# Three key tiles a turn in a similarity stage, and queries and keys scattered in two column halves

## The edit

The similarity stage takes three steps a turn instead of two, with six buffers for the squares instead of five. The scatter is split into two column halves, blocks 0 to 3 and blocks 4 to 6: the first is issued as soon as 8 of the 14 parts are there, with twice the number of transfers in all. A preload of ScalarE's table at the start of the attention block is left out.

```diff
-        NSM = 5
+        NSM = 6
...
-                for n in range(0, NSIM + 2, 2):
-                    if n < NSIM:
-                        pe_sims(pe, n)
-                        pe_sims(pe, n + 1)
-                    if n >= 2:
-                        pe_y(pe, n - 2)
-                        pe_y(pe, n - 1)
+                for n in range(0, NSIM + TURN, TURN):
+                    for m in range(n, min(n + TURN, NSIM)):
+                        pe_sims(pe, m)
+                    for m in range(max(n - TURN, 0), min(n, NSIM)):
+                        pe_y(pe, m)
...
+            SCATTERED = [(0, 4), (4, NQC)]
...
-            def scatter(queue, dst, k, src, landed):
+            def scatter(queue, dst, k, src, cols, landed):
                 for h in range(HEADS):
-                    queue.dma_start(dst[SCORE_ROWS * k:SCORE_ROWS * (k + 1), h, :],
-                                    src[SCORE_ROWS * h:SCORE_ROWS * (h + 1), :]).then_inc(landed, 16)
+                    queue.dma_start(dst[SCORE_ROWS * k:SCORE_ROWS * (k + 1), h, cols],
+                                    src[SCORE_ROWS * h:SCORE_ROWS * (h + 1), cols]).then_inc(landed, 16)
...
                     pool.tensor_tensor(LO4[u % 2][:, cols], F4[:, u % 4, :], HI4[u % 2][:, cols], ALU.subtract).then_inc(low_ready, 1)
-                pool.wait_ge(low_ready, 2 * NQC)
-                for dst, k, src in ((KB, 1, LO4[1]), (QB, 2, LO4[0])):
-                    scatter(pool, dst, k, src, low_landed)
+                    for first, end in SCATTERED:
+                        if u + 1 == 2 * end:
+                            pool.wait_ge(low_ready, 2 * end)
+                            for dst, k, src in ((KB, 1, LO4[1]), (QB, 2, LO4[0])):
+                                scatter(pool, dst, k, src, slice(QC * first, QC * end), low_landed)
...
-                sp.wait_ge(qk_hi, 2 * NQC)
-                for dst, k, src in ((QB, 0, Q4), (KB, 0, K4), (QB, 1, Q4), (KB, 2, K4)):
-                    scatter(sp, dst, k, src, high_landed)
+                for first, end in SCATTERED:
+                    cols = slice(QC * first, QC * end)
+                    sp.wait_ge(qk_hi, 2 * end)
+                    for dst, k, src in ((QB, 0, Q4), (KB, 0, K4), (QB, 1, Q4), (KB, 2, K4)):
+                        scatter(sp, dst, k, src, cols, high_landed)
...
-                pe.wait_ge(high_landed, 16 * 4 * HEADS)
-                pe.wait_ge(low_landed, 16 * 2 * HEADS)
+                pe.wait_ge(high_landed, 16 * 4 * HEADS * len(SCATTERED))
+                pe.wait_ge(low_landed, 16 * 2 * HEADS * len(SCATTERED))
...
-                act.preload_act_table_set(LN_EXP)
```

More of the change, by code:

```diff
@@ L395, in build @@
             NSIM = NCH * KT
-            assert NSIM % 2 == 0
+            TURN = 3
+            assert TURN <= SIM_SLOTS and 2 * TURN <= SQ_SLOTS
             def pe_sims(pe, n):
```

## The computation

```
x = x + conv(groupnorm(x))          # similarity: t = x W;  y = relu(xn xn^T)^2 t
t = tokens(x)                       # 3136 tokens of 64 channels
t = t + block(ln(t))                # ffn, attention (4 heads of 16, relative bias), conv over tokens, ffn
t = t + experts(ln(t))              # 16 experts, the best 2 by a softmax gate
```

## Where the time went without the edit

| what | before |
|---|---|
| median of 3 runs | 979.61 us (979.19 to 980.27) |
| profiled execution, its time | 982.83 us |
| profiled execution, span of the slowest core | 980.9 us |
| busy in the span: TensorE, VectorE, ScalarE, GpSimd | 91%, 72%, 66%, 14% |
| TensorE's wait for the squares from 68.97 us | 3.88 us |
| DMA share, 250 to 255 us | 1.03 |
| VectorE's preparation in the attention block | 260.53 to 262.51 us |
| TensorE's granted clock, 255 to 260, 260 to 275, 280 to 290 us | 0.94, 0.50, 1.00 |

### One profiled run, no edit

The page is one execution under the profiler, slowest core; times in us unless marked ns, Lnnn a source line. Parts: engine busy times, 40 slices in busy tenths (PEclk is TensorE's granted clock), DMA queues, the critical chain, the costliest instruction groups (busy, mean ns, idle before and its releaser), DMA issues. The chain is left out here.

```text
span 980.9 us, 19570 instructions; the slowest of 8 cores (971.3 to 980.9 us)
## 1 busy us (share of the span) xinstructions
PE 892.9 (91%) x7992; PEld 328.9 (34%) x7992; DVE 702.8 (72%) x997; ACT 649.7 (66%) x1267; POOL 136.8 (14%) x128
## 2 busy tenths in 40 slices
PE   4989999898598998998999999999898998899998
PEld 3433333333333332222222222223244433333333
DVE  2676777647699898998988989840069647877775
ACT  3545655775345768888888887899963476566654
POOL 0597000006000000000000000000100001334433
PEclk9998999998789999999999999999998998999999
DMA  8000000001700000000000000000000000000000
GB/s 205 2 1 1 1 1 1 0 1 26 172 1 2 1 3 1 1 2 1 2 2 1 1 2 1 2 2 2 2 0 1 1 1 1 1 11 6 6 6 10
DMA packets 10393, 11.91 MB, mean 12 GB/s; under 512 B 7904, under 2 KB 8736, under 8 KB 10144
## 3 DMA queue, kind: packets, MB, share of 16 engines
q1 hardware_dynamic: 9632, 8.41, 3.8%
q0 software_dynamic: 384, 1.61, 0.7%
q10 hardware_dynamic: 288, 0.66, 0.3%
HBM read 5.05 MB, written 0.80 MB: 6 GB/s over the span
## 5 line engine op out<-in xcount | busy, mean ns | idle before, releaser
L1058 ACT ACTIVATE PR<-ps 128x512 f32<-128x512 f32 (+2 forms) x700 | 333.5, 637 | 96.8 <-PE ps L1020 93.5
L743 DVE TENSOR_REDUCE pmx<-ps 128x2 f32<-128x896 f32 x343 | 356.2, 1086 | 50.1 <-PE ps L731 47.1
L1020 PE MATMUL ps<-QB,KB 98*32 98x512 f16 (+2 forms) x2800 | 202.4, 360 | 20.6 <-DMA KB<-G 8.6
L990 PE MATMUL ps<-PR,V 128*32 128x512 f32 (+2 forms) x1400 | 165.6, 547 | 1.1 <-ACT PR L1058 1.1
L452 DVE TENSOR_TENSOR PR<-PR 128x784 f32<-128x784 f32 x100 | 100.2, 1042 | 40.9 <-ACT PR L534 40.8
L534 ACT ACTIVATE PR<-ps 128x784 f32<-128x784 f32 x100 | 77.6, 823 | 61.5 <-PE ps L407 61.1
L1020 PEld LDWEIGHTS ps<-QB,KB 98*32 98x32 f16 x2800 | 62.1, 95 | 164.5 <-ACT PR L1058 101.7
L731 PE MATMUL ps<-G,hall 64*128 64x448 f16 x560 | 92.4, 360 | 11.4 <-DVE pmx L743 11.3
L1265 ACT ACTIVATE PR<-ps 128x448 f32<-128x448 f32 x112 | 61.1, 547 | 51.2 <-PE ps L1215 50.3
L1296 DVE TENSOR_TENSOR PR<-PR,ps 128x448 f32<-128x448 f32 x112 | 69.3, 621 | 33.1 <-ACT PR L1265 33.1
L426 PE MATMUL ps<-PR,V 128*64 128x392 f32 x400 | 79.2, 515 | 4.7 <-DVE PR L452 4.6
(11 more groups left out here) (223 smaller groups left out, 894.7 us busy)
## 6 DMA issues: line engine op xcount, KB each, us to landing
QB<-Z SPq DMA_DIRECT2D x8, 196.0 KB, 6.6
KB<-G SPq DMA_DIRECT2D x8, 196.0 KB, 8.2
KB<-in_w_e SPq DMA_DIRECT2D x2, 512.0 KB, 8.7
xt<-in_x SPq DMA_DIRECT2D x2, 392.0 KB, 6.8
KB<-XHL POOLq DMA_DIRECT2D x4, 196.0 KB, 6.7
QB<-XHL POOLq DMA_DIRECT2D x4, 196.0 KB, 9.5
out<-V SPq DMA_DIRECT2D x7, 112.0 KB, 2.0
tab<-in_tables ACTq DMA_DIRECT2D x1, 576.0 KB, 4.2
```

The source lines that it names most:

```text
L743: dve.tensor_reduce(pmx[:, 2 * n:2 * n + 2, kc:kc + 1], ps[:, 3 + 2 * (g % 2):5 + 2 * (g % 2), 0:QC], AX.X, ALU.max).then_inc(max_read[g % ...
L990: mm = pe.matmul(ps[32 * h:32 * h + 32, 7, 0:w], V[:, k, 32 * h:32 * h + 32], PR[:, k % PV_SLOTS, h, 0:w], start=(k == 0), stop=(k == KT - 1))
L1020: mm = pe.matmul(ps[KEY_TILE * q:KEY_TILE * (q + 1), score_bank(i, n), 0:AWIDTHS[i]], KB[0:MROW + 2, h, keys], QB[0:MROW + 2, h, chunk(i)] ...
L1058: act.activation(PR[:, j % PV_SLOTS, h, 0:AWIDTHS[i]], ps[:, score_bank(i, n), 0:AWIDTHS[i]], ACT.Exp).then_inc(exp_ready, 1)
```

## Forecast, written ahead of the run

TensorE was taken to pace the similarity stage, DMA bytes the wait before the scores, VectorE the attention. Savings of 4 (pace) + 1 (hidden wait) + 5 (scatter) + 1 (clock) = 11 us gave 968.5 us, range 964.5 to 973.5.

## Timing with the edit

The kernel now needs 1.5% less time.

| what | before | after |
|---|---|---|
| median | 979.40 us (4 runs) | 965.44 us (4 runs), 964.14 us of the three undisturbed |
| ratio, 95% interval | | 0.9847 (0.9821 to 0.9874) |
| profiled execution, its time and the span of its slowest core | 982.83, 980.9 us | 966.75, 965.0 us |

The account below looks back on a forecast made before the run.

Parts of the forecast that it names:

- Pace of the turn: Similarity stage: a turn of three takes about 3.72 us, 1.24 a tile instead of 1.28; 4 us less over 100 tiles.
- of the 3.88 us for which TensorE waits … I take 1 us as hidden: Similarity stage at 69 us, while GpSimd splits expert weights: the squares' longer lead over the outputs hides 1 us.
- Scatter, priced at 5 us earlier: End of projection stage: first half issued 7.2 us earlier, scores start near 261 us instead of 266.37, 5 us earlier.
- The allowance of 2 us for more and shorter transfers: Scatter at the end of the projection stage: twice as many, shorter packets cost 2 us.
- VectorE's preparation in the new block capped the gain: Start of attention: VectorE's preparation ends at 262.51 us, which caps the earlier scatter's gain at about 5 us.
- VectorE bounds the whole attention behind: Attention stage behind the first scores: VectorE, not TensorE, bounds it; no separate size given.
- The granted clock of 0.50 behind the long wait may partly return: 1 us: Behind the long wait for the scatters before the scores: the granted clock of 0.50 partly returns, 1 us gained.
- The table load left out, priced at nothing: Start of the attention block: ScalarE's table load falls into time that nobody waits for; no gain or loss.
- The danger named: Projections: doubled transfers double their time, GpSimd's issuing holds projections back; scores start at 280 us, kernel about 988; slower 0.03.

## Review

### Why the prediction was right in its direction and too small

The kernel became 15.0 us faster (ratio 0.9847), where 11.1 were forecast. The main cause is the similarity stage: three tiles a turn shorten it by 9.25 us, from 141.28 to 132.03, and the earlier scatter gives the attention stage another 5.7 us. With the turn of three alone the kernel took 9.8 us less, with the scatter alone 5.9 us less. Of the 3.9 us by which the forecast fell short, 3.6 to 3.7 lie in one term, the hold-up of the squares; pace and scatter gave 0.6 and 0.7 more than priced, and the 1 us for the clock did not show.

- **Pace of the turn, priced at 4 us: right, if 0.6 us low.** A turn of two tiles took 2.56 us and each further tile adds 1.16, so 0.24 us of a turn are fixed and are now paid once for three tiles instead of two. With GpSimd's long instructions cut up, so that nothing else disturbs the stage, two tiles a turn took 134.34 us and three took 129.75: 4.6 us. The Trainium skill, in "TensorEngine Tiling (Array Packing)", Key Properties, says that changing the tiling mode drains TensorE. The fixed 0.24 us a turn agree with that (the bursts change between 64 rows and 64 columns), though no run here changes the mode alone.

- **The step that failed: "of the 3.88 us for which TensorE waits … I take 1 us as hidden".** This was the gain from the longer lead of the squares over the outputs that read them. The mechanism was named and its size was wrong: it gave 4.6 to 4.7 us. GpSimd splits the expert weights with a cast of 1.89 us and a subtraction of 4.67 us, and one square on VectorE then takes 4.83 us instead of 0.97. With both instructions cut into 16 pieces, the stage of the kernel before fell by 6.9 us and no square took over 1.20 us; with three tiles a turn the same cut gave 2.3 us. So the longer turn hid 6.9 − 2.3 = 4.6 us of the hold-up; the stage's 9.25 us less the 4.6 of the pace leave 4.65. Two things were left out of the price. First, the lead grew by more than 1 us: with two tiles a turn the outputs begin 1.1 us after the first of their squares ends, with three 2.8 us, so 1.7 us more of a hold-up are covered, and TensorE's wait for squares fell from 4.3 us in all to 1.9. Second, the wait cost the clock as well. The granted clock fell to 0.50 toward the end of the wait (at 71.7 us) and stayed there for 6.8 us, on two of the 8 cores for 3.4, so that the next bursts on the slowest core took 1.57, 2.14 and 2.55 us instead of 0.88, 1.17 and 1.54: 2.7 us more. In the full change the clock stayed at 1.00 there on six of 8 cores, and with the pieces on all 8.

 The Trainium skill, in "SBUF — State Buffer", Who interferes with whom, says that a VectorE instruction with two inputs in SBUF contends with a GpSimd instruction that reads SBUF, and not with one that only writes it. The trace agrees: the square reads its tile twice and was held by the subtraction, while a memset of GpSimd of 10.55 us at 82.46 us held none (two squares in 1.86 us).

- **Scatter, priced at 5 us earlier: 5.7 us for VectorE's first maximum in the attention stage, and 6.4 us for the first score.** The first issue went from 14.25 to 21.45 us ahead of the last row maximum, which is the 7.2 us that were read off. The allowance of 2 us for more and shorter transfers was too much: with the scatter in halves, but both issued as late as before, it took 25.8 us from the first issue to the first score instead of 24.8. The first score no longer waits for data. It comes 4.15 us after the last maximum on every core, which is the max rows, their copies, and the change of blocks. Beyond that an earlier scatter can give nothing. VectorE's preparation in the new block capped the gain, as the prediction said: in the trace after, the first maximum follows it without a wait (250.79 us, the preparation 248.89 to 250.87 us). That VectorE bounds the whole attention behind, as the prediction put it, is not shown: its fifth maximum there already waits 0.84 us for TensorE, and from 400 to 420 us of the trace before VectorE was busy for 18.0 us and TensorE for 19.6.

- **"The granted clock of 0.50 behind the long wait may partly return: 1 us": not shown.** The clock still fell to 0.50 at the seam on all 8 cores. It stayed there for 10.2 us on five cores, 13.7 on two and 17.1 on one, where it had been 17.1 us on seven and 20.5 on one. But most of the time that went had lain in the long wait, where TensorE had nothing to do: behind VectorE's first maximum the clock stood at 0.50 for 9.0 us before and 8.1 after (medians). From that maximum on the kernel took 709.2 us instead of 709.9, but single cores differ in it by 5.4 us before and 6.5 after, so the 0.7 us could be anything. The spread goes with lower clock later on: cores that spent another 5 to 6 us at 0.50 behind the seam took 707.6 to 708.9 us, those with 18 to 24 us took 710.8 to 714.2. Why it falls there was not tried.

- **The table load left out, priced at nothing: right.** In the kernel before, the load of 1.28 us at 259.88 us lay in the long wait for the transfers. With the scatter alone and the load kept, it delayed the first exponential by 0.5 us, and yet the stretches of the seam were those of the full change on six of 8 cores, and 0.3 us longer on two.

- **The danger named, the projections held back as GpSimd issues transfers between its subtractions: not seen.** It issues 8 transfers between two subtractions (4.1 us), but the stretch from the similarity stage to the last maximum stayed at 78.32 us. ScalarE's copy waited 0.77 us for it once, ahead of nothing that mattered.

### What to carry to other kernels

A wait in the trace of TensorE costs more than its length when the clock falls behind it (here 3.88 us and 2.7 more), so price it with the slow bursts that follow, and price a longer lead by the distance from a producer's end to its reader, which the timeline shows. Where the transfers fill the DMA engines and start late, starting the first part of them early is worth the time by which it is earlier, until the next wait takes over; look ahead for that wait (here the row maxima and the change of blocks took over after 6.4 of 7.2 us). Where a long instruction of GpSimd reads beside two-input work of VectorE that others wait for, try it in pieces: here the two instructions took 27.3 us in pieces instead of 6.7, no square took over 1.20 us, and the kernel gained 7.0 us.

### What the hardware showed that was not expected

- Cutting GpSimd's cast and subtraction (1.89 and 4.67 us) into 16 pieces each made them 11.58 and 15.64 us long, and yet with two tiles a turn the stage became 6.9 us shorter and the kernel 7.0, nearly half of what the whole change gave.
- A wait of 1.93 us left the clock at 1.00 on six cores and was followed by 0.50 on two, in the same kernel with the same wait: a stage of 132.0 or 133.6 us. With the turn of three alone it fell on none of 8.
- 48 transfers of about half the size (112 and 84 KB instead of 196), issued together, took about 1 us longer in sum than 24 (25.8 against 24.8 us from the first issue to the first score).
